# A four-layer graph network on one core: the edge records' way into src order, by scattered records and by one-hot products

## The chip, the cores and the metric

The kernel runs on one core of one Trainium2 chip. The metric is the device time of one execution in microseconds (us); lower is better. Three executions of the kernel before took 4338.33, 4344.05 and 4345.88 us.

## What is computed

A graph of 3125 nodes with 256 features and 53,125 edges (`src`, `dst`, 16 attributes and a weight each; `dst` is sorted in the inputs) goes through four layers, each on the rectified layer norm of x and added back to x:

```python
def _L0_gnn_ref(seq, edge_row, edge_col, edge_vals, W, bias):
    seq_fts = jnp.einsum('ni,oi->no', seq, W)
    messages = edge_vals[:, None] * seq_fts[edge_col]
    out = jax.ops.segment_sum(messages, edge_row, num_segments=N_NODES)
    return jax.nn.relu(out + bias)
...
h = jnp.maximum(_layernorm(x, axis=-1), 0.0)
x = x + _L0_gnn_ref(h, src, dst, edge_weight, L0_gnn_W, L0_gnn_bias)      # edge_row=src, edge_col=dst
h = jnp.maximum(_layernorm(x, axis=-1), 0.0)
x = x + _L1_gnn_ref(h, edge_index_t, ...)      # attention over edges, summed by dst
h = jnp.maximum(_layernorm(x, axis=-1), 0.0)
x = x + _L2_gnn_ref(h, edge_index, ...)        # GAT, summed by dst
h = jnp.maximum(_layernorm(x, axis=-1), 0.0)
x = x + _L3_gnn_ref(h, edge_index, edge_attr_16, ...)   # relu([h_src, h_dst, attr] W1 + b1) W2 + b2, summed by src
```

Layers 0 and 3 sum over `src`, layers 1 and 2 over `dst`. So two orders of the edges are needed: by the tile of `dst` (the inputs' own order, since `dst` is sorted) and by the tile of `src` (a tile is 128 nodes; there are 25). In each order the edges of a tile fill whole chunks of 128 places; 440 chunks in all (`NC`).

## The kernel before

The program is a list of phases. Each is a block in which the five engines run their own instruction lists, and the next block begins when all have ended. The phases that matter here:

- **Set-up** (`setup_phase`). The edges lie as 125 partitions x 425 columns (`EP`, `EC`). VectorE compares each edge's src tile with the 25 tile numbers in one operation of 10,625 elements (L258), counts (L262), and TensorE adds up the counts over partitions. `places_in_buckets` then runs 25 prefix scans (L118), multiplies by the comparison (L120), and reduces (L121) to `pos_b`: the place of each edge in src order. ScalarE copies weight, 16 attributes and `dst` into records `fields_b` of 19 numbers (`RB`), and the DRAM table `rec_b` is filled with the values of an empty place.
- **Scatter** (`scatter_phase`). For each of the 425 columns, ScalarE copies the column's places and records into a ring of five (L372, L373), and the POOL queue issues an indirect DMA that writes 125 records of 76 bytes to their rows of `rec_b` (L384). The ring is free again when the DMA has landed. Beside it TensorE turns the weights of five matrices, VectorE takes the layer norm's statistics (L736, L741), the counts of `dst` tiles (L415, L417), the tile of each chunk in both orders (L432, L436) and the row starts (L440 to L449).
- **Sort by dst** (`sort_by_dst_phase`) runs only if `dst` is out of order; here it is a branch that is not taken.
- **Orders** (`load_orders_phase`). The POOL queue gathers the rows of `dst` and `src` in dst order (L634, L637), VectorE makes keys and lanes of them, SyncE writes the keys to DRAM and reads them back (L645, L652); the three last numbers of every record of `rec_b` come back as `rec_b_sb` (L642), and VectorE copies them to `dst_at`, `lane_b` and `weight` (L717 to L719). ScalarE writes the first layer's normed rows `h` (L677), which SyncE stores as `h_table` at the end (L669).
- **Layer 0's sum** (`sum_phase`, 110 groups of 4 chunks): the POOL queue gathers the `h` rows named by `dst_at` (L977), ScalarE weights them (L1560), VectorE makes the one-hot of `lane_b` (L1598), TensorE multiplies (L1584), VectorE adds (L1608).
- **Projections** p0 and p1 (`project_phase`, 26 node tiles each) with the statistics of a norm between them. The POOL queue has nothing to do in these phases.
- Layer 3's message phase alone reads the attributes from `rec_b` (its group of 5 chunks at a time).

What sets the order is the order in which each engine's list is written, and semaphores between engines; there is no scheduler. Loops over rounds are register loops (`rounds`).

## Time and profile before

| | us |
|---|---|
| median of three executions | 4344.05 |
| the profiled execution, by the clock of the runs | 4339.47 |
| its span in the profile | 4337.7 |
| set-up, to the first instruction of the scatter phase | 101.3 |
| scatter phase and the branch behind it | 101.3 to 766.2 |
| orders phase, to the first gather of layer 0 | 766.2 to 861.9 |
| layer 0's sum | 861.9 to 1432.9 |
| p0 | 1432.9 to 1469.6 |
| p1 | 1483.1 to 1562.4 |

| engine | busy, share of the span |
|---|---|
| PE | 2574.7 us, 59% |
| DVE | 2737.7 us, 63% |
| ACT | 1868.6 us, 43% |
| POOL | 2294.6 us, 53% |

The engine names are the profile's: PE is TensorE, DVE VectorE, ACT ScalarE, POOL GpSimd, SP SyncE; PEld is TensorE's loading of weights. An engine's duration includes the time in which it is held up inside an instruction. "idle before" tells how long an engine stood still before an instruction, and what released it. For a DMA that POOL issues, the POOL row is the time in which POOL builds it; the landing comes later. The share of busy time over the whole span says little here: the first 862 us are another program than the rest.

### The profile page before, as it was taken

How to read it: one execution, taken by the hardware profiler on the slowest of the kernel's cores; microseconds unless marked ns; L12 is line 12 of the kernel's file. 1: busy time of each engine (PE TensorE's matmuls, PEld its weight loads, DVE VectorE, ACT ScalarE, POOL GpSimd, SP SyncE). 2: the span in 40 equal slices, each digit the busy share in tenths (PEclk: the TensorE clock that was granted, in tenths of full speed). 3: DMA queues.
4: the chain of work that ended last, by engine and by line, in shares of the span. 5: the costliest groups of instructions: out<-in, count | busy, mean ns of one | idle time of the engine just before them, and what ended most of it. 6: DMA issues, size and time to landing. Idle time of an engine off the chain costs nothing. (4 is left out here: it accounts for less than half of the span.)

```text
span 4337.7 us, 60867 instructions
## 1 busy us (share of the span) xinstructions
PE 2574.7 (59%) x9833; PEld 1593.1 (37%) x9879; DVE 2737.7 (63%) x5762; ACT 1868.6 (43%) x5072; POOL 2294.6 (53%) x2227
## 2 busy tenths in 40 slices
PE   0000000055555767787775477777368999999798
PEld 0000000034333445565553344444124444444465
DVE  7800000255555659999986777777867888888545
ACT  0122222133333235655550366666214777777421
POOL 0877777177777036666640377777103555555200
PEclk9999999977777889998998787787679999999899
DMA  4111111933333256666651344444224666666500
GB/s 126 10 7 7 7 7 7 67 105 102 103 103 103 36 173 200 189 198 187 196 146 47 93 123 122 122 121 121 19 104 142 178 174 176 175 174 178 156 0 30
DMA packets 342121, 470.51 MB, mean 108 GB/s; under 512 B 163843, under 2 KB 247616, under 8 KB 341930
## 3 DMA queue, kind: packets, MB, share of 16 engines
q0 software_dynamic: 127648, 356.11, 30.5%
q1 hardware_dynamic: 209777, 106.07, 10.5%
q10 hardware_dynamic: 4640, 7.73, 0.5%
q8 instruction: 18, 0.29, 0.0%
q14 instruction: 38, 0.31, 0.0%
HBM read 426.33 MB, written 43.22 MB: 108 GB/s over the span
## 5 line engine op out<-in xcount | busy, mean ns | idle before, releaser
L1864 POOL DMA_INDIRECT x_nodes<-dst_table,m_idx x440 | 416.5, 946 | 585.4 <-ACT m_idx L1872 294.3
L1110 POOL DMA_INDIRECT l_gathered<-value_key_table,l_idx x448 | 452.2, 1009 | 374.5 <-ACT l_idx L1122 154.4
L384 POOL DMA_INDIRECT rec_b<-row_b,at_b x425 | 527.9, 1242 | 229.7 <-ACT row_b L373 120.0
L1110 POOL DMA_INDIRECT l_gathered<-xl_table,l_idx x448 | 468.7, 1046 | 336.5 <-ACT l_idx L1122 192.3
L977 POOL DMA_INDIRECT l_gathered<-h_table,l_idx x440 | 417.3, 948 | 225.8 <-issue 112.5
L1584 PE MATMUL l_ps_sums<-l_values,l_is_lane 128*128 128x257 f32 x880 | 322.3, 529 | 325.3 <-ACT l_values L1560 325.3
L1966 PE MATMUL m_ps_sums<-x_nodes 128*128 128x512 f32 x880 | 467.1, 613 | 9.9 <-ACT x_nodes L1895 4.4
L1953 PE MATMUL m_ps_hidden<-src_parts,m_lane_is 128*128 x880 | 417.3, 556 | 5.1 <-issue 3.7
L1381 DVE TENSOR_TENSOR sums<-sums,l_ps_sums 128x264 f32 (+1 forms) x896 | 377.6, 421 | 52.8 <-PE l_ps_sums L1246 22.6
L1246 PE MATMUL l_ps_sums<-l_values,l_is_lane 128*128 128x272 f32 x896 | 349.5, 529 | 101.5 <-issue 51.9
L1246 PE MATMUL l_ps_sums<-x_nodes 128*128 128x264 f32 x896 | 285.2, 432 | 157.0 <-DVE sums L1381 80.0
L1584 PEld LDWEIGHTS l_ps_sums<-l_values,l_is_lane 128*128 128x128 f32 x880 | 220.4, 262 | 426.8 <-issue 291.3
L686 PE MATMUL ps_order_turn<-ident,lane_rows_f 110*128 110x110 f32 x4 | 1.0, 404 | 623.6 <-DVE lane_rows_f L706 623.6
L2033 DVE TENSOR_TENSOR x_nodes<-x_nodes,m_ps_hidden 128x512 f32<-128x512 f32 x440 | 302.4, 687 | 103.0 <-PE m_ps_hidden L1956 80.1
L1923 ACT ACTIVATE x_nodes<-x_nodes 128x512 f32<-128x512 f32 x440 | 277.6, 631 | 189.5 <-DVE x_nodes L2033 184.5
L451 DVE RECIPROCAL rstd<-dev 128x26 f32<-128x26 f32 x1 | 0.3, 317 | 551.1 <-ACT dev L376 551.1
L1608 DVE TENSOR_TENSOR sums<-sums,l_ps_sums 128x257 f32 x440 | 186.2, 423 | 237.1 <-PE l_ps_sums L1584 233.2
L372 ACT COPY at_b<-pos_b 125x1 int32 (+1 forms) x425 | 81.3, 191 | 580.3 <-DMA rec_b<-row_b,at_b 524.8
L2015 DVE TENSOR_TENSOR sums<-sums,m_ps_sums 128x512 f32 x440 | 300.3, 682 | 2.6 <-PE m_ps_sums L1966 1.2
L1216 PE MATMUL l_ps_rows<-query,wvkq 128*128 x896 | 263.5, 413 | 28.2 <-DVE l_ps_scan L1508 23.6
L1246 PEld LDWEIGHTS l_ps_sums<-l_values,l_is_lane 128*128 128x128 f32 x896 | 188.1, 243 | 188.3 <-issue 83.9
L1246 PEld LDWEIGHTS l_ps_sums<-x_nodes 128*128 128x128 f32 x896 | 170.8, 205 | 232.2 <-DVE sums L1381 118.5
(321 smaller groups left out, 5606.5 us busy)
## 6 DMA issues: line engine op xcount, KB each, us to landing
l_lane_row<-lane_rows_a SPq DMA_DIRECT2D x224, 128.0 KB, 3.4
m_lane_row<-lane_rows SPq DMA_DIRECT2D x88, 160.0 KB, 3.8
l_gathered<-value_key_table,l_idx POOLq DMA_INDIRECT x448, 3.9
l_gathered<-xl_table,l_idx POOLq DMA_INDIRECT x448, 2.8
l_gathered<-h_table,l_idx POOLq DMA_INDIRECT x440, 2.7
x_nodes<-dst_table,m_idx POOLq DMA_INDIRECT x440, 3.8
rec_b<-row_b,at_b POOLq DMA_INDIRECT x425, 2.7
value_key_table<-p_slots SPq DMA_DIRECT2D x26, 256.0 KB, 2.0
```

What stands on the lines that cost most here:

```text
L384: pool.indirect_dma_start(k.rec_b, bass.IndirectOffsetOnAxis(at_b[:, j:j + 1], 0), row_b[:, j, :], None).then_inc(s_done[j], 16)
L977: pool.indirect_dma_start(gathered[:, u, j, :], None, table, bass.IndirectOffsetOnAxis(idx[:, u, j:j + 1], 0)).then_inc(s_landed[u], 16)
L1110: pool.indirect_dma_start(gathered[:, c, j, :], None, table, bass.IndirectOffsetOnAxis(idx[:, c, j:j + 1], 0))\
L1246: nc.tensor.matmul(ps_sums[:, BANK[q % 2][j], 0:sum_w], is_lane[:, q, j, :], values[:, q, j, :], start=True, stop=True).then_inc(s_sums, 1)
L1381: nc.vector.tensor_tensor(to, to, ps_sums[:, BANK[q % 2][j], 0:sum_w], ALU.add).then_inc(s_added, 1)
L1584: nc.tensor.matmul(ps_sums[:, G * u + j, 0:width], is_lane[:, u, j, :], values[:, u, j, :], start=True, stop=True).then_inc(s_sums, 1)
L1864: pool.indirect_dma_start(gathered[:, c, :], None, table, bass.IndirectOffsetOnAxis(idx[:, u, j:j + 1], 0))\
L1923: nc.scalar.activation(gathered[:, m, :], gathered[:, m, :], ACT.Relu).then_inc(s_hidden, 1)
L1953: nc.tensor.matmul(ps_hidden[:, j, :], lane_is[:, u, j, :], parts[:, at(tile, 1), part, :].rearrange("p o d -> p (o d)"), start=(part == 0 ...
L1966: nc.tensor.matmul(ps_sums[:, m % 2, :], is_lane[:, m % ring, :], gathered[:, m % ring, :], start=True, stop=True).then_inc(s_ps_sums, 1)
L2015: nc.vector.tensor_tensor(to, to, ps_sums[:, m % 2, :], ALU.add).then_inc(s_sums, 1)
L2033: nc.vector.tensor_tensor(gathered[:, m % ring, :], gathered[:, m % ring, :], ps_hidden[:, j, :], ALU.add).then_inc(s_added, 1)
```

## The change

1. **Layout.** The edges lie as 128 partitions x 415 columns (`EF`) plus one column of 5 edges (`REST`): `EB` = 416 columns.
2. **Set-up.** 25 comparisons of 416 elements each and 25 scans (started at zero) alternate on VectorE. The last column of the scans is the count. 25 masked additions (`running` + first place, times the comparison) follow, and TensorE sums their results over tiles by 25 float32 products with the identity into `ps_pos`, as they come. VectorE makes of it the place `pos_i`, its chunk `pos_chunk` and its lane `pos_lane`, and four values of each edge: weight in two parts (a rounded one and what is left), dst, and lane in the src tile plus 1. The attributes are loaded unchanged into SBUF. `rec_b` now has rows of 16 numbers (64 bytes).
3. **Products in place of scattered numbers.** `place_phase` makes the tables `weight`, `dst_at` and `lane_b` in PSUM. Per edge column and per value, one product adds the outer product of the lane's one-hot times the value (128 x 128) and the chunk's one-hot (128 x 440), both of type F32R. 416 columns x 4 values are 1664 products, written as 52 turns of two groups of four columns. In each group VectorE makes the lanes' one-hots and multiplies them with the values; ScalarE makes the chunks' one-hots by |x - c| and 1 - that, rectified, for 7 of 8 columns and VectorE for the eighth.
4. **The scatter.** Only attributes are scattered, straight from SBUF and without copies by ScalarE, with eight DMAs in flight: 312 columns in `place_phase`, 36 during p0 and 68 during p1 (`LATE`), where a POOL block is new.
5. **The orders' work** (row gathers of dst and src after the 130th scatter, keys, lanes, `new_node`, lowest flags), the statistics, the weights' turns, `h` and its store, row by row, are spread over the 52 turns. The tiles of chunks are reduced from 110 x 4 rows and turned by TensorE, in place of L432 and L436. The phases `scatter_phase` and `load_orders_phase` are gone; the branch of the sort comes before `place_phase`.

The core of the diff:

```diff
-RB = EA + 3
+EF = E // P
+EB = EF + 1
+REST = E - EF * P
+LATE = (36, 68)
+EN = EB - sum(LATE)
...
-                nc.vector.tensor_tensor(is_tile[:, :, :], tile_f[:, :].unsqueeze(1).to_broadcast([EP, TR, EC]), ...
-                nc.vector.tensor_reduce(counts[:, :], is_tile[:, :, :], AX_X, ALU.add).then_inc(s_counts, 1)
+                edges_in(0)
+                for t in range(TR):
+                    if t + 1 < TR:
+                        edges_in(t + 1)
+                    dve.wait_ge(s_is, t + 1)
+                    nc.vector.tensor_tensor_scan(running[:, t, :], zeros_c[:, :], is_tile[:, t, :], 0.0, ALU.add,
+                                                 ALU.add).then_inc(s_run, 1)
...
-                dve.wait_ge(s_rec, 2)
-                places_in_buckets(nc, step, is_tile[:, :, :], running[:, :, :], first_f[:, :], zeros_c[:, :],
-                                  pos_f[:, :], k.pos_b[:, :])
+                for t in range(TR):
+                    nc.vector.scalar_tensor_tensor(running[:, t, :], running[:, t, :], first_f[:, t:t + 1], is_tile[:, t, :],
+                                                   ALU.add, ALU.mult).then_inc(s_masked, 1)
...
+                for t in range(TR):
+                    pe.wait_ge(s_masked, t + 1)
+                    ins = nc.tensor.matmul(ps_pos[:, :], k.ident[:, :], running[:, t, :], start=(t == 0), stop=(t == TR - 1))
...
+def scatter_columns(pool, k, first, last, pos, attr, offset, s_done, begun=0):
+    for n, c in enumerate(range(first, last)):
+        rows = REST if c == EF else P
+        j, turn = (begun + n) % len(s_done), (begun + n) // len(s_done)
+        if turn:
+            pool.wait_ge(s_done[j], 16 * turn)
+        pool.indirect_dma_start(k.rec_b, bass.IndirectOffsetOnAxis(pos[0:rows, c - offset:c - offset + 1], 0),
+                                attr[0:rows, c - offset, :], None).then_inc(s_done[j], 16)
...
+            @block.gpsimd
+            def _(pool):
+                scatter_columns(pool, k, 0, START_COLUMN, k.pos_i, k.attr, 0, s_done)
+                pool.wait_ge(s_start, 1)
...
+                scatter_columns(pool, k, START_COLUMN, EN, k.pos_i, k.attr, 0, s_done, begun=START_COLUMN)
+                all_scattered(pool, EN, s_done)
...
+                def chunks(g, n):                                    # scalar
+                    u, c = g % 2, C4 * g
+                    if g >= 2:
+                        act.wait_ge(s_placed, g - 1)
+                    for j in range(n):
+                        ins = nc.scalar.activation(places[:, u, j, :], k.chunk_ids[:, :], ACT.Abs,
+                                                   bias=k.pos_chunk[:, c + j:c + j + 1], scale=-1.0)
+                    ins.then_inc(s_far, 1)
+                    act.wait_ge(s_far, g + 1)
+                    nc.scalar.activation(places[:, u, 0:n, :], places[:, u, 0:n, :].bitcast(F32), ACT.Relu, bias=1.0,
+                                         scale=-1.0).then_inc(s_near, 1)
...
+                        for j in range(C4):                          # tensor
+                            for v in range(V):
+                                ins = nc.tensor.matmul(ps_place[:, bank[v], 0:NC], lanes[:, u, v, j, :], places[:, u, j, :],
+                                                       start=(first and u == 0 and j == 0 and v != 1),
+                                                       stop=(last and u == 1 and j == C4 - 1 and v != 0))
+                        ins.then_inc(s_placed, 1)
...
+                def lanes_of(g):                                     # vector
+                    u, c = g % 2, C4 * g
+                    if g >= 2:
+                        dve.wait_ge(s_lanes, g - 1)
+                    nc.vector.tensor_tensor(is_lane[:, u, :, :], k.lane[:, :].unsqueeze(1).to_broadcast([P, C4, P]),
+                                            k.pos_lane[:, c:c + C4].unsqueeze(2).to_broadcast([P, C4, P]),
+                                            ALU.is_equal).then_inc(s_is, 1)
+                def valued(g):
+                    u, c = g % 2, C4 * g
+                    if g >= 2:
+                        dve.wait_ge(s_placed, g - 1)
+                    dve.wait_ge(s_is, g + 1)
+                    nc.vector.tensor_tensor(lanes[:, u, :, :, :], is_lane[:, u, :, :].unsqueeze(1).to_broadcast([P, V, C4, P]),
+                                            k.values[:, :, c:c + C4].unsqueeze(3).to_broadcast([P, V, C4, P]),
+                                            ALU.mult).then_inc(s_lanes, 1)
...
+                for i in range(TURNS):
+                    lanes_of(2 * i)
+                    valued(2 * i)
+                    lanes_of(2 * i + 1)
+                    same_chunk(i)
+                    valued(2 * i + 1)
...
-        k.rec_b = nc.dram_tensor("rec_b", ((NC + G) * P, RB), F32).ap()
+        k.rec_b = nc.dram_tensor("rec_b", (NC * P, EA), F32).ap()
...
-                scatter_phase(nc, k, a)
                 sort_by_dst_phase(nc, k)
-                load_orders_phase(nc, k, h_table)
+                place_phase(nc, k, a, h_table)
...
-                project_phase(nc, k, "p0", KC, D, k.w0, copy_rows, add_relu, setup=keep_degree)
+                project_phase(nc, k, "p0", KC, D, k.w0, copy_rows, add_relu, setup=keep_degree,
+                              late=(EN, EN + LATE[0]))
```

The order on two engines, as the built programs have it. POOL before, from the end of the set-up: five scatters, then a loop of five (84 rounds), each behind a wait on ScalarE's copy.

```order
L384 DMA rec_b<-row_b,at_b 56832x19 x5
L66 UNCONDITIONAL_BRANCH
L66 ISA
L384 DMA rec_b<-row_b,at_b 56832x19
L382 REGISTER_ALU
```

POOL in the change, the whole of `place_phase` and the new blocks in p0 and p1 (`attr_rows` and `late_attr` are the attributes in SBUF):

```order
L372 DMA rec_b<-attr_rows,pos_i 56320x16 x130
L502 DMA dst_rows<-by_dst_dst,start_of_row 110x128 x4
L505 DMA src_rows<-by_dst_src,start_of_row 110x128 x4
L372 DMA rec_b<-attr_rows,pos_i 56320x16 x182
...
L1174 DMA l_gathered<-h_table,l_idx 128x256 x8
...
L372 DMA rec_b<-late_attr,late_pos 56320x16 x36
...
L372 DMA rec_b<-late_attr,late_pos 56320x16 x68
```

The scatters have moved past the whole of layer 0's sum for 36 and 68 columns, and the row gathers stand in the middle of the rest.

DVE in the change, the third and fourth turns of `place_phase` (`place_is_lane` are the lanes' one-hots, `place_lanes` these times the values, `place_chunks` the chunk's one-hot):

```order
L600 TENSOR_TENSOR place_is_lane<-lane,pos_lane 128x512
L609 TENSOR_TENSOR place_lanes<-place_is_lane,edge_values 128x2048
L600 TENSOR_TENSOR place_is_lane<-lane,pos_lane 128x512
L617 TENSOR_SCALAR place_chunks<-chunk_ids,pos_chunk 128x440
L609 TENSOR_TENSOR place_lanes<-place_is_lane,edge_values 128x2048
L657 TENSOR_SCALAR dst_tile_i<-dst_r 125x425
L658 CAST dst_tile<-dst_tile_i 125x425
L600 TENSOR_TENSOR place_is_lane<-lane,pos_lane 128x512
L609 TENSOR_TENSOR place_lanes<-place_is_lane,edge_values 128x2048
```

What stood alone on DVE beside the scatter before (statistics, counts, tables) now stands between such turns; each turn has four `TENSOR_TENSOR` whose two inputs are both in SBUF.

ACT in the change, one turn of `place_phase`:

```order
L517 ACTIVATE place_chunks<-chunk_ids,pos_chunk 128x440 x4
L521 ACTIVATE place_chunks<-place_chunks 128x1760
L517 ACTIVATE place_chunks<-chunk_ids,pos_chunk 128x440 x3
L521 ACTIVATE place_chunks<-place_chunks 128x1320
```

The 850 small copies that ACT made for the scatter are gone from its list, and 52 such turns stand in their place.

## Rows read from the trace of the kernel before

**Rows 1.** The page: POOL's busy tenths in 40 slices of 108 us.

```profile
POOL 0877777177777036666640377777103555555200
```

**Rows 2.** Stretches: us, PE, PEld, DVE, ACT, POOL busy, PEclk, DMA share, GB/s.

```profile
300.00:500.00 200.00, 0.00 (x0) 0.00 (x0) 0.00 (x0) 41.29 (x269) 159.12 (x135) 1.00 0.11 7
950.00:1000.00 50.00, 29.74 (x80) 20.05 (x80) 25.66 (x79) 18.59 (x51) 37.82 (x41) 0.73 0.35 105
3500.00:3550.00 50.00, 49.27 (x170) 23.46 (x172) 43.17 (x76) 37.77 (x89) 27.25 (x29) 1.00 0.63 176
```

**Rows 3.** Timeline of the set-up: start us, us, engine, line, operation.

```profile
45.11 24.98 DVE L118 TENSOR_TENSOR_SCAN running<-zeros_c,first_f,is_tile 125x425 f32<-125x425 f32 x25 [14.01 <-ACT fields_b L226]
...
101.29 0.19 ACT L372 COPY at_b<-pos_b 125x1 int32<-125x1 int32 x1 [55.25 <-PEq L165]
```

**Rows 4.** The scatters, line L384: min/median/max ns, first and last start; who waited.

```profile
L384 POOL DMA_INDIRECT rec_b<-row_b,at_b x425: 1182/1187/12198, 102.7 to 761.0; - x142
...
  ACT at_b L372: 524.8, 417
```

**Rows 5.** Timeline, DVE operations and scatters side by side.

```profile
130.49 11.23 DVE L415 TENSOR_TENSOR is_dst_tile<-dst_tile,tile_ids 125x10625 bf16<-125x10625 f32 x1
130.58 12.20 POOL L384 DMA_INDIRECT rec_b<-row_b,at_b  x1 [0.30 <-issue]
...
198.67 1.19 POOL L384 DMA_INDIRECT rec_b<-row_b,at_b  x1 [0.31 <-issue]
198.76 2.90 DVE L432 TENSOR_TENSOR past<-chunk_ids,ends_a 1x2640 f32<-1x2640 f32 x1
...
200.16 2.56 POOL L384 DMA_INDIRECT rec_b<-row_b,at_b  x1 [0.30 <-issue]
```

**Rows 6.** The scatters from 160 to 211 us: count, busy, mean ns, idle.

```profile
L384 POOL DMA_INDIRECT rec_b<-row_b,at_b x28 | 45.3, 1619 | 8.5 <-issue 7.9 <-ACT row_b L373 0.6
```

**Rows 7.** Timeline of the orders phase.

```profile
768.73 1.01 POOL L634 DMA_INDIRECT dst_rows<-by_dst_dst,start_slots  x1 [0.30 <-issue]
...
849.20 0.39 SPq L669 DMA_DIRECT2D h_table<-h  x1
```

**Rows 8.** The gathers of layer 0, line L977, 128 rows each.

```profile
L977 POOL DMA_INDIRECT l_gathered<-h_table,l_idx x440: 942/946/1008, 861.9 to 1419.7; - x147
```

**Rows 9.** DVE groups from 100 to 860 us, by shape.

```profile
L725 DVE TENSOR_TENSOR new_node<-key_rows 128x3612 f32<-128x3612 f32 x1 | 3.9, 3922 | 18.5 <-DMA key_rows<-keys_in_row 18.5
...
L709 DVE TENSOR_SCALAR own_rows<-lane_rows_f 110x512 f32<-110x512 f32 x1 | 0.4, 427 | 0.0
```

**Rows 10.** ACT: four scalings in the timeline; two groups by shape.

```profile
888.80 1.70 ACT L1560 ACTIVATE l_values<-l_gathered,weight 128x256 f32<-128x256 f32 x4
...
L1133 ACT ACTIVATE x_nodes<-x_nodes 128x512 f32<-128x512 f32 x112 | 70.6, 630 | 3.6
...
L1895 ACT ACTIVATE x_nodes<-x_nodes 128x640 f32<-128x640 f32 x88 | 64.8, 737 | 2.9
```

**Rows 11.** PE: layer 0 at low and full clock; line L1966 of the message phase.

```profile
890.75 3.79 PE L1584 MATMUL l_ps_sums<-l_values,l_is_lane 128*128 128x257 f32 x8 [1.88 <-ACT l_values L1560]
...
900.87 2.00 PE L1584 MATMUL l_ps_sums<-l_values,l_is_lane 128*128 128x257 f32 x8 [1.45 <-ACT l_values L1560]
...
L1966 PEld LDWEIGHTS m_ps_sums<-x_nodes x880: 186/189/353, 3308.9 to 4066.4; 128*128 128x128 f32 x176
L1966 PE MATMUL m_ps_sums<-x_nodes x880: 592/592/1222, 3308.9 to 4066.8; 128*128 128x512 f32 x176
```

**Rows 12.** Timeline: the ends of p0 and p1.

```profile
1432.92 0.71 ACT L2149 COPY p_rows<-sums 128x256 f32<-128x256 f32 x2 [4.53 <-PEq L1546]
...
1469.20 0.42 DVE L2156 SCALAR_TENSOR_TENSOR x_nodes<-p_spare,x_nodes 128x256 f32<-128x256 f32 x1
...
1483.09 1.09 ACT L2112 ACTIVATE p_rows<-x_nodes,shift,rstd 128x256 f32<-128x256 f32 x2 [1.10 <-PEq L790]
...
1562.35 0.40 SPq L2059 DMA_DIRECT2D x_table<-x_nodes  x1
```

More of the change, by code:

```diff
@@ new lines, in place_phase @@
+        src_f, dst_f, lane_f, own, keys = (room([CR, CQ, P]) for _ in range(5))
+        no_key = sb("no_key", [1, (NCB - NC) * P + 2], F32)
+        lane_h = sb("lane_rows_h", [CR, CQ, P], BF16)
+        no_lane = sb("no_lane", [1, (NCB - NC) * P], BF16)
+        key_rows = sb("key_rows", [P, NS, P + 2], F32)
+        lowest = sb("lowest", [P, 2, NS], F32)
+        ps_place = tmp.enter_context(nc.psum_tensor("ps_place", [P, 3, 512], F32))
+        ps_w = tmp.enter_context(nc.psum_tensor("ps_w", [P, KC, KC, P], F32))
@@ new lines, in place_phase @@
+        ps_total = tmp.enter_context(nc.psum_tensor("ps_dst_total", [P, TR], F32))
+        ps_tiles = tmp.enter_context(nc.psum_tensor("ps_tiles", [1, 512], F32))
+        ps_turn = tmp.enter_context(nc.psum_tensor("ps_order_turn", [P, 2, CQ, P], F32))
+        s_is, s_lanes, s_far, s_near, s_same, s_placed = (
+            new_semaphore(f"s_place_{n}") for n in ("is", "lanes", "far", "near", "same", "placed"))
+        s_done = [new_semaphore(f"s_scattered{j}") for j in range(8)]
+        s_w, s_rows, s_turn, s_kept = (new_semaphore(f"s_w_{n}") for n in ("raw", "rows", "turned", "kept"))
@@ new lines, in _ @@
+                with nc.allow_non_contiguous_dma(reason="a few hundred numbers"):
+                    sp.dma_start(k.lowest.rearrange("n s b -> b n s"), lowest[0:SB, :, :]).then_inc(s_lowest_out, 16)
+                sp.wait_ge(s_lowest_out, 16)
+                for n, (passes, first) in enumerate(((k.passes_on, 1), (k.passes_back, 0))):
+                    sp.dma_start(passes[:, :, first:first + SB], k.lowest[n:n + 1, :, :]).then_inc(s_lowest_out, 16)
+                for t in range(LOWEST_AT + 4 - ROWS_AT, T):
+                    store(t)
@@ L390, in _, with turn @@
             @block.tensor
             def _(pe):
+                bank = (0, 0, 1, 2)
+                def turn(i, first, last):
+                    for u in range(2):
+                        g = 2 * i + u
+                        pe.wait_ge(s_lanes, g + 1)
+                        pe.wait_ge(s_near, g + 1)
+                        if u == 1:
+                            pe.wait_ge(s_same, i + 1)
+                        for j in range(C4):
[4 more added lines that the diff above has]
+                        ins.then_inc(s_placed, 1)
@@ L392, in _, with turns @@
+                def turns(first, last):
+                    with pe.Fori(first, last) as i:
+                        turn(i, False, False)
+                turn(0, True, False)
+                turns(1, WEIGHTS_AT)
                 pe.wait_ge(s_w, 16 * len(turned))
@@ L840, in project_phase @@
         s_beside = sem("beside")
+        s_late = [sem(f"late{n}") for n in range(8)] if late else None
         s_kept = [sem(f"kept{u}") for u in range(2)]
```

667 lines of the change are left out of this document (375 added, 292 removed).

## Prediction

> **What bounds the kernel now.** I went from the page's slices to stretches, then to the timeline of the first 862 us, and last to the groups that price the new work. The slices show POOL at seven tenths through the first seven of them while all else is nearly still [rows 1]; 300 to 500 us has 135 scatters, ACT at a fifth and PE and DVE at nothing [rows 2]. So the 425 scatters set the time from 101.3 to 764 us. A scatter takes POOL 1.19 us, 0.30 us pass before the next, and ACT waits 525 us in all for landings before it may refill the ring of five [rows 4]: 425 in 663 us is 1.56 us each, of which 1.49 is POOL alone. Landings are almost hidden, the builder of DMAs is not. Ahead of that stands a set-up whose last 56 us, from the scans on, are DVE's alone [rows 3], behind it 96 us of orders (766.2 to 861.9), much of it waiting for small transfers to land. The whole edit lies in the 862 us before layer 0's first gather [rows 8] and in p0 and p1.
>
> **Set-up.** It ended at 101.3. Now: keys and two casts until 7 us; 25 scans of 1.00 us [rows 3] with 25 comparisons of 0.38 us (my reading of an operation of this kind, 0.427 us for 512 elements [rows 9], for 416), 35 us; sums over partitions and the short chain, 4 us: 46. Then 25 masked additions on DVE (0.6 us each, at 1.04 ns per element [rows 9]) are hidden behind PE's 25 float32 products of 416 columns. A pass over 257 columns is 0.25 us at full clock and 0.47 at what I read as the half clock [rows 11], two passes per product, so 0.8 or 1.5 us: 20 to 38 us. Six operations on the result take 2.7 us. The end is at 69 to 87; I take 76, as PE runs without pause there and the stretch with PE at 98% has clock 1.00 [rows 2]. With the untaken branch and two block changes, place_phase begins at 79.
>
> **The turns.** Per turn on ACT: four scalings of 256 columns take 1.70 us, 0.425 each; 512 to 640 columns is 630 to 737 ns, 0.84 ns per column [rows 10]. So 0.58 us at 440 columns, seven are 4.1; the two rectifications of 1760 and 1320 are 1.7 and 1.3; with its waits on its own results 7.3 us. On DVE: two multiplications of 2048 elements at 2.3 us, two comparisons of 512 at 0.65, one of 440 at 0.4 [rows 9]: 6.3 us. On PE: a chunk of the message phase takes 757.5/440 = 1.72 us [rows 11] and holds two F32R and one bfloat16 product of 512 columns and two float32 passes of 512, each 0.50 us by layer 0's rate. That leaves 0.72 us for the three, 0.24 each, 0.21 for 440 columns and 6.7 us for 32. If the bfloat16 one were free it would be 0.31 each. Three engines near 7 us: 52 turns are 380 us by ACT (393 with the 26 rows of h), and DVE's own sum is 330 plus 64 for the moved statistics, counts and tables. Those come in lumps that two buffers can't smooth, so the turns end between 394 and 457 us; I take 430.
>
> **POOL in place_phase** is what I expect to end last. It has 312 scatters and 8 gathers. The new scatter has 128 rows in place of 125; the orders' gathers of 110 rows take 1.01 us [rows 7], layer 0's of 128 rows 0.946 [rows 8], the old scatters of 125 rows 1.19. The price doesn't rise with rows, nor with bytes (a layer 0 row has 1024, a record 76). I take the row with the same 128: 0.95 + 0.30 = 1.25 us, and keep 1.49 as the other end. 320 x 1.25 = 400 us.
>
> To this comes what DVE takes from POOL. A DVE operation with both inputs in SBUF ran from 130.49 to 141.72, and the scatter begun at 130.58 took 12.20 us: until that operation's end and 1.06 more. A scatter begun just before the 2.90 us operation of 198.76 took its usual 1.19, the one begun within it 2.56 [rows 5]. So a scatter needs something early in its life that such an operation holds to its end, and DVE is not slowed in return. Between 160 and 211 us, 28 scatters average 1.619 us in place of 1.187 [rows 6], 12.1 us lost over seven such operations: 1.73 each, their length less 1.17. In a turn the two multiplications of 2.3 us lose 1.1 to 1.3 each and the short comparisons about 0.15: 130 to 150 us over 52 turns; 140. With the last landing and the block's ends 5: place_phase lasts 400 + 140 + 5 = 545 us, and the turns' 430 are hidden in it. The row gathers stand behind the 130th scatter, which comes at about 215 us, so DVE stops for them at turn 28; POOL scatters unhindered meanwhile, and this changes no sum. The orders' 96 us are hidden too, since the last of that work comes in turn 41.
>
> So place_phase ends at 79 + 545 = 624, and with 2 us to the next block's first gather layer 0 begins at 626 in place of 862: 236 us less.
>
> **p0 and p1** have no POOL work that could hide more: p0 lasts from 1432.9 to 1469.6, p1 from 1483.1 to 1562.4 [rows 12]. 36 scatters are 45 us, 2 for being held by L2156 (two SBUF inputs), 3 for landing: 50 against 37, 13 more. 68 are 85 and 3: 88 against 79, 9 more. Together 22. At 1.49 us a scatter it would be 22 and 25. Reading attributes in rows of 64 bytes, not 76, is of the same 64 useful bytes: nothing.
>
> **Sum.** 4339.5 (the profiled execution; 2 of it outside its span) - 236 + 22 = 4125.5. The median shown is 4.6 above that execution, so I say 4130.
>
> **Rivals.**
> - *POOL is not held.* The new inputs are spread over groups by zero strides, and perhaps what held POOL was the single size of those operations. Then place_phase is the turns' 430 and 5 us, layer 0 begins at 516, and 346 - 22 = 324 less: 4016, with the 4.6 about 4020. Against: three rows show the hold, also at 2.90 us [rows 5], and those inputs were spread too. The Trainium skill (SBUF — State Buffer, Who interferes with whom) says that a VectorE operation with two SBUF inputs holds only GpSimd work that reads SBUF, and infers that descriptor generation, which writes, is not stopped by it; by that rule the time would be this rival's. The 12.20 us row is against it.
> - *The hold goes both ways.* If a DVE operation waited in turn for a scatter being built, the two would add up: 52 x 5.9 = 307 us of such operations and 320 x 0.95 = 304, together 611, and 5 for the ends: layer 0 at 697, 165 - 22 less: 4197, about 4200. The Trainium skill (the same section) has the pair held by whichever starts first, for the whole instruction. The operation at 198.76 kept its 2.90 us beside a scatter already begun, which speaks against it.
> - *A scatter still costs 1.49 us.* 477 + 135 + 5 = 617, layer 0 at 698, 164 less, p0 and p1 47 more: 4223, about 4227.
> - *PE bounds the turns*, each product behind its own weight load (0.19 us [rows 11]): 0.40 us, 1664 of them are 666, place_phase 671: layer 0 at 752, 110 - 22 less: 4252, about 4256. For: PE has never run such a stream here. Against: a message chunk of 1.72 us has no room for that.
> - *Slower.* The same exposed loads while PE's clock is low half the time: with the half clock's factor 3.79/2.00 [rows 11], 0.58 us a product, 965 us; layer 0 begins at 1051, and the kernel takes 4339.5 + 189 + 22 = 4551, about 4555. It decides from 0.45 us a product on: (862 - 22 - 79 - 7)/1664. The stretch of layer 0 with PE at 60% had clock 0.73 [rows 2], so a starved PE is possible; a PE that bounds is not starved, which is why I give it little.
>
> **Chances.** Forecast 0.47, not held 0.22, 1.49 us 0.12, both ways 0.06, PE bound 0.09, slower 0.04. A change below 0.2% (9 us) can't be told from none; no case lies there, and I leave 0.01 for it. Faster 0.95. The forecast's own range, with the set-up from 69 to 87, loss from 106 (each multiplication loses only 2.3 - 1.25) to 190 (a scatter caught at random, 1.65 of 2.3 us), is 4090 to 4190. For 8 in 10 it takes in the unheld case and the 1.49 us one and leaves out PE's cases: 4000 to 4230.
>
> **What the changed profile would show.** The first attribute scatter near 80 us; scatters of 0.95 us at the least and a mean of 1.3 to 1.5 in place_phase, with long ones that end about 0.8 us after a multiplication of line L609; POOL still scattering when PE's products have ended, and for some 100 us then at 1.25 us each; turns of 7 to 8 us; products spaced at 0.21 us. p0 about 50 us, p1 about 88, each with a POOL DMA as its last event. If POOL is done before PE, or if the minimum of a scatter is 1.19 us, the step on POOL was wrong; if products are spaced over 0.3 us, the one on PE.

## The result, and the profile after

The changed kernel takes 4147.39 us (median of 4 runs, 4144.75 to 4149.89), the kernel before on the same chip 4343.83: a ratio of 0.955 with a 95% interval of 0.9533 to 0.9566, so 196 us or 4.5% faster. The forecast was 4130, its range 4000 to 4230. The profiled execution took 4144.75 us, 4142.7 of it its span.

The page's slices of the changed kernel, to set beside [rows 1]:

```profile
PE   4887804556567477877754677776089999999798
POOL 3888876777766566666502777774005555555100
```

POOL is still busy for eight tenths of the first slices, but PE now works beside it. The 0 in PE's sixth slice (518 to 621 us) is a stretch in which POOL scatters alone. The timeline of the set-up (start us, us, engine, line, operation):

```profile
7.00 0.35 DVE L288 TENSOR_SCALAR is_tile<-tile_f 128x416 bf16<-128x416 f32 x1
7.27 1.02 DVE L295 TENSOR_TENSOR_SCAN running<-zeros_c,is_tile 128x416 f32<-128x416 f32 x1
8.20 0.35 DVE L288 TENSOR_SCALAR is_tile<-tile_f 128x416 bf16<-128x416 f32 x1
...
40.97 19.11 PE L274 MATMUL ps_pos<-running,ident 128*128 128x416 f32 x50
```

The comparison begins 0.09 us before the scan ahead of it is over, and the scan 0.08 us before its comparison is: a pair takes 1.20 us, where the two durations add up to 1.37. The 25 products on PE take 19.11 us. The first scatter starts at 67.42 us. This is what became of the scatters, and of layer 0's gathers, which begin when the phase is over, in the view of their lines (min/median/max ns, first and last start), beside [rows 4] and [rows 8]:

```profile
L372 POOL DMA_INDIRECT rec_b<-attr_rows,pos_i x312: 954/959/4152, 67.4 to 627.1; - x156
...
L1174 POOL DMA_INDIRECT l_gathered<-h_table,l_idx x440: 940/946/1006, 637.2 to 1195.8; - x147
```

Layer 0 begins at 637.2 in place of 861.9, 224.7 us earlier. A scatter by itself is 0.96 us and 0.30 more until the next. How much longer it gets in the turns, the timeline shows from 124 to 134 us, beside [rows 5]:

```profile
124.51 2.27 DVE L609 TENSOR_TENSOR place_lanes<-place_is_lane,edge_values 128x2048 fp32r<-128x2048 f32 x1
124.70 2.91 POOL L372 DMA_INDIRECT rec_b<-attr_rows,pos_i  x1 [0.30 <-issue]
...
127.92 0.96 POOL L372 DMA_INDIRECT rec_b<-attr_rows,pos_i  x1 [0.30 <-issue]
128.14 2.29 DVE L609 TENSOR_TENSOR place_lanes<-place_is_lane,edge_values 128x2048 fp32r<-128x2048 f32 x1
129.18 2.08 POOL L372 DMA_INDIRECT rec_b<-attr_rows,pos_i  x1 [0.30 <-issue]
...
131.37 2.27 DVE L609 TENSOR_TENSOR place_lanes<-place_is_lane,edge_values 128x2048 fp32r<-128x2048 f32 x1
131.56 2.91 POOL L372 DMA_INDIRECT rec_b<-attr_rows,pos_i  x1 [0.31 <-issue]
```

The three scatters that start 0.19, 1.04 and 0.19 us into a multiplication end 0.83 us after it; the one that starts 0.22 us ahead of one keeps its 0.96. The multiplications keep 2.27 to 2.29 us. In the stretches (length; PE, PEld, DVE, ACT, POOL busy; PEclk; DMA share; GB/s) the end of the phase stands apart:

```profile
300.00:500.00 200.00, 157.37 (x709) 134.92 (x708) 153.19 (x127) 163.04 (x221) 168.55 (x104) 0.91 0.19 33
520.00:628.00 108.00, 0.00 (x0) 0.00 (x0) 1.70 (x3) 0.00 (x0) 82.08 (x86) 0.52 0.03 7
```

Until 520 four engines share the work, then POOL scatters alone for 108 us at 1.26 us each. The timeline at p0 and p1, beside [rows 12]:

```profile
1208.98 0.71 ACT L2348 COPY p_rows<-sums 128x256 f32<-128x256 f32 x2 [4.68 <-PEq L1743]
...
1255.96 0.96 POOL L372 DMA_INDIRECT rec_b<-late_attr,late_pos  x1 [0.31 <-issue]
...
1274.45 1.09 ACT L2309 ACTIVATE p_rows<-x_nodes,shift,rstd 128x256 f32<-128x256 f32 x2 [1.09 <-PEq L980]
...
1359.90 0.87 POOL L372 DMA_INDIRECT rec_b<-late_attr,late_pos  x1 [0.31 <-issue]
1368.09 0.39 SPq L2256 DMA_DIRECT2D x_table<-x_nodes  x1
```

From p0's start to p1's it is 65.5 us where it was 50.2 (the statistics between them included), and p1 lasts 93.6 us where it was 79.3. Together 29.6 us longer, and 224.7 - 29.6 is the 195 by which the span shrank.

### The profile page after: what moved, and what is told of

Same layout as the page of the kernel before. It is cut to its first block and busy times, and to the rows that moved or that the text cites. A ratio compares the mean times of both kernels' runs of the same rounds, so it can differ in the third digit from the quotient of the medians.

```text
span 4142.7 us, 62541 instructions
## 1 busy us (share of the span) xinstructions
PE 2971.9 (72%) x11557; PEld 1935.1 (47%) x11603; DVE 2977.0 (72%) x6088; ACT 2092.9 (51%) x4688; POOL 2320.8 (56%) x2219
## 5 line engine op out<-in xcount | busy, mean ns | idle before, releaser
L372 POOL DMA_INDIRECT rec_b<-attr_rows,pos_i x312 | 453.7, 1454 | 158.1 <-issue 158.1
L552 PE MATMUL ps_place<-place_chunks,place_lanes 128*128 128x440 f32 x1664 | 366.1, 377 | 89.4 <-DVE place_lanes L609 45.2
L552 PEld LDWEIGHTS ps_place<-place_chunks,place_lanes 128*128 128x128 f32 x1664 | 318.5, 195 | 135.8 <-issue 60.7
L2230 DVE TENSOR_TENSOR x_nodes<-x_nodes,m_ps_hidden 128x512 f32<-128x512 f32 x440 | 302.6, 688 | 102.3 <-PE m_ps_hidden L2153 79.3
L517 ACT ACTIVATE place_chunks<-chunk_ids,pos_chunk 128x440 fp32r<-128x440 f32 x364 | 212.1, 650 | 120.6 <-PE ps_place L552 68.6
```

The lines of the kernel that those rows point to most:

```text
L372: pool.indirect_dma_start(k.rec_b, bass.IndirectOffsetOnAxis(pos[0:rows, c - offset:c - offset + 1], 0), attr[0:rows, c - offset, :], None ...
L552: ins = nc.tensor.matmul(ps_place[:, bank[v], 0:NC], lanes[:, u, v, j, :], places[:, u, j, :], start=(first and u == 0 and j == 0 and v != 1),
L2230: nc.vector.tensor_tensor(gathered[:, m % ring, :], gathered[:, m % ring, :], ps_hidden[:, j, :], ALU.add).then_inc(s_added, 1)
```

## The experiments

Kernels that ran together are compared with the kernel before on the same chip: it took 4347.4 us beside two_inputs, psum_input, psum_lanes and psum_late, 4353.5 beside early_rows, late1, rows125 and bytes76, 4345.9 beside psum_29_68, short_only and rows_mixed, and 4351.25 beside before120. psum_lanes, psum_late and psum_29_68 are medians of four executions; every other experiment, and the kernel before beside the second group and beside before120, is a single one.

### What holds a scatter

**two_inputs** adds twenty multiplications behind DVE's final copies, into buffers that nobody needs any more:

```diff
                 step(nc.vector.tensor_copy(k.weight[:, :], ps_place[:, 0, 0:NC]))
+                for _ in range(20):
+                    step(nc.vector.tensor_tensor(lanes[:, 0, :, :, :], is_lane[:, 0, :, :].unsqueeze(1).to_broadcast([P, V, C4, P]),
+                                            k.values[:, :, 0:C4].unsqueeze(3).to_broadcast([P, V, C4, P]), ALU.mult))
```

> Twenty more multiplications of 2048 elements with both inputs in SBUF, one behind the other on DVE, after its final copies (519.9 us in the trace of the change), while POOL has 108 us of scatters left at 1.26 us each. Theory (such an operation holds a scatter that starts within it until its end and 0.83 us more): one scatter fits per operation, 2.33 us in place of 1.26, so 20 x 1.07 = 21 us: the last scatter of place_phase ends at about 649 in place of 628, the kernel takes about 21 us more than the change's 4145. Rival (scatters are long in place_phase for another reason: landings, the ring, the reads of attributes beside PE and ACT): the scatters stay at 1.26 us, last end 628, time as the change's within 3 us.

**psum_input** has the same twenty, whose first input is in PSUM (the edit against two_inputs):

```diff
-is_lane[:, 0, :, :].unsqueeze(1).to_broadcast([P, V, C4, P]),
+ps_w[:, :, :, :].rearrange("p i o q -> p (i o) q").unsqueeze(1).to_broadcast([P, V, C4, P]),
```

> The same twenty multiplications at the same place, of the same size, but with one input read from PSUM (a bank that TensorE no longer uses), the other from SBUF. Theory (it takes two inputs in SBUF): scatters stay at 0.96 us + 0.30, last end 628, the kernel as the change within 3 us. Rival (any long operation of DVE holds a scatter, whatever it reads): as two_inputs, last end near 649 and about 21 us more.

two_inputs took 4168.39 us, psum_input 4146.79. The timeline of two_inputs:

```profile
522.11 11.60 DVE L787 TENSOR_TENSOR place_lanes<-place_is_lane,edge_values 128x2048 fp32r<-128x2048 f32 x5
522.60 2.63 POOL L372 DMA_INDIRECT rec_b<-attr_rows,pos_i  x1 [0.30 <-issue]
525.53 2.02 POOL L372 DMA_INDIRECT rec_b<-attr_rows,pos_i  x1 [0.30 <-issue]
527.86 2.02 POOL L372 DMA_INDIRECT rec_b<-attr_rows,pos_i  x1 [0.30 <-issue]
```

And of psum_input:

```profile
520.67 46.47 DVE L787 TENSOR_TENSOR place_lanes<-ps_w,edge_values 128x2048 fp32r<-128x2048 f32 x20
521.17 0.96 POOL L372 DMA_INDIRECT rec_b<-attr_rows,pos_i  x1 [0.30 <-issue]
522.44 0.96 POOL L372 DMA_INDIRECT rec_b<-attr_rows,pos_i  x1 [0.30 <-issue]
```

One scatter per multiplication, 2.33 us in place of 1.26, 21.6 us in all; with one input in PSUM nothing at all, though DVE is as busy (46.47 us both times, so scatters don't slow DVE either). So for this operation it is not that DVE is busy, nor for how long, but that both of its inputs are in SBUF. The Trainium skill (SBUF — State Buffer, Who interferes with whom) says that a VectorE instruction with two SBUF inputs contends with GpSimd instructions that read SBUF, and that one with at most one SBUF input, outside the 2-port perf modes, does not contend with GpSimd; both runs agree. Its inference that descriptor generation is not stopped by such a tensor_tensor, since it needs only the write interface, is contradicted by the 2.02 us rows.

### The hold taken away

**psum_lanes** keeps the one-hot lanes and the row of lane numbers in PSUM. The banks come free because the orders' transposes use the banks of the weights and of the tables' tiles once these are done:

```diff
-        is_lane = sb("place_is_lane", [P, 2, C4, P], F32)
-        ps_total = tmp.enter_context(nc.psum_tensor("ps_dst_total", [P, TR], F32))
-        ps_tiles = tmp.enter_context(nc.psum_tensor("ps_tiles", [1, 512], F32))
-        ps_turn = tmp.enter_context(nc.psum_tensor("ps_order_turn", [P, 2, CQ, P], F32))
+        ps_spare = tmp.enter_context(nc.psum_tensor("ps_tiles", [P, 512], F32))
+        is_lane = tmp.enter_context(nc.psum_tensor("place_is_lane", [P, 2, C4, P], F32))
+        lane = tmp.enter_context(nc.psum_tensor("ps_lane", [P, P], F32))[:, :]
+        ps_total, ps_tiles_r = ps_spare[:, NC:NC + TR], ps_spare[0:1, 0:NC]
+        ps_turn = (ps_w[:, :, :, :].rearrange("p i o q -> p (i o) q"), ps_spare[:, :].rearrange("p (i q) -> p i q", q=P))
...
-                    nc.vector.tensor_tensor(is_lane[:, u, :, :], k.lane[:, :].unsqueeze(1).to_broadcast([P, C4, P]),
+                    nc.vector.tensor_tensor(is_lane[:, u, :, :], lane.unsqueeze(1).to_broadcast([P, C4, P]),
...
+                step(nc.vector.tensor_copy(lane, k.lane[:, :]))
                 for i in range(TURNS):
```

> The one-hot lanes (is_lane) and the row of lane numbers are kept in PSUM, so that neither the comparison nor the valued multiplication of a turn has two inputs in SBUF; banks for it come free by putting the orders' transposes into banks that are done. Theory: the mean scatter falls from 1.45 to about 0.97 us, POOL is done at 65 + 312 x 1.26 + 10 = 470, the stall of 22 us before L698 goes since the row gathers come at 229, the turns end near 498 and bound the phase: layer 0's first gather near 508 in place of 637, the kernel near 4017, ratio to the kernel before 0.925. Rival (the hold has another cause, or reading PSUM makes the multiplications so slow that DVE bounds): scatters stay at 1.45, or turns reach 9 us: time within 30 us of the change's 4147.

**psum_late** is psum_lanes with

```diff
-LATE = (36, 68)
+LATE = (26, 60)
```

> psum_lanes with LATE = (26, 60) in place of (36, 68): 18 columns more in place_phase, where POOL then has some 28 us to spare, and 18 fewer beside the projections. Theory: place_phase stays bound by the turns; p0 falls back from about 51 to about 38 us (26 scatters are 33 us, less than its 36.7 without any), p1 from 93 to about 80 (60 are 76 us): 25 us less than psum_lanes. Rival (place_phase is still bound by POOL): 18 x 1.26 = 23 us come back there and nothing is gained.

**psum_29_68** is psum_lanes with

```diff
-LATE = (36, 68)
+LATE = (29, 68)
```

> psum_lanes with LATE = (29, 68): seven columns more in place_phase, 9 us, which is what POOL had to spare there in its trace (last scatter over at 480.8, layer 0's first gather at 499.4, of which some 9.5 are the last landing and the block's end). Theory (each scatter costs 1.26 to 1.3 us wherever POOL bounds, nothing where the turns do): place_phase as long as in psum_lanes, p0 9 us shorter: 9 us less than psum_lanes, 2 to 3 us less than psum_late. Rival (the spare time was less): the same as psum_late or psum_lanes within 2 us.

psum_lanes took 4006.31 us, ratio 0.9219 (0.9203 to 0.9234); psum_late 4000.03, 0.9202 (0.9187 to 0.9218); psum_29_68 4001.49, 0.9210 (0.9195 to 0.9225). The scatters of psum_lanes, in the groups from 64 to 640 us and in the timeline of the same stretch of turns:

```profile
L372 POOL DMA_INDIRECT rec_b<-attr_rows,pos_i x312 | 305.5, 979 | 160.6 <-issue 158.3 <-DMA rec_b<-attr_rows,pos_i 2.3
```

```profile
125.67 0.96 POOL L372 DMA_INDIRECT rec_b<-attr_rows,pos_i  x1 [0.30 <-issue]
126.93 0.96 POOL L372 DMA_INDIRECT rec_b<-attr_rows,pos_i  x1 [0.30 <-issue]
```

The same group of the changed kernel:

```profile
L372 POOL DMA_INDIRECT rec_b<-attr_rows,pos_i x312 | 453.7, 1454 | 158.1 <-issue 158.1
```

148 us of scatter time are gone. POOL is done at 480.8, the products end at 495.7, and layer 0 begins at 499.4, 138 us earlier: now the turns bound the phase, and 141 us of the time are saved. (508 and 4017 us were expected, with 10 us from the last product to layer 0's first gather; it took 3.7.)

The scatters of psum_lanes are not all free. Two of them stand out:

```profile
369.26 3.91 DVE L722 TENSOR_TENSOR new_node<-key_rows 128x3612 f32<-128x3612 f32 x1
369.55 4.46 POOL L372 DMA_INDIRECT rec_b<-attr_rows,pos_i  x1 [0.30 <-issue]
...
379.36 2.38 POOL L372 DMA_INDIRECT rec_b<-attr_rows,pos_i  x1 [0.31 <-issue]
379.58 2.03 DVE L726 TENSOR_SCALAR new_node<-new_node 128x3612 f32<-128x3612 f32 x1
```

The first operation compares two inputs in SBUF, and its scatter ends 0.84 us behind it, as in the turns. The second has a single input, and still the scatter that began 0.22 us ahead of it took 1.42 us more than 0.96 and ended 0.13 us behind it; it is the same in psum_late, psum_29_68 and short_only (0.12 us behind). This operation goes over 3612 elements in 2.03 us, where the comparison of as many takes 3.91. So two inputs in SBUF are what makes the multiplication hold a scatter, but not the only thing that can; which operations with one input do was not tried.

psum_late and psum_29_68 tell what a late scatter costs. psum_late put 18 columns back: layer 0 came at 515.1, since POOL was then the last again (its scatters end at 504.5), p0 got 13.0 us shorter and p1 10.4. Its expectation had 28 us to spare in place_phase; there were 9, because I had set POOL's end at 470 (480.8 measured: the first scatter comes 3 us later, and from it to the last one's end it is 412.5 us where I had 403) and left the 9 us from the last scatter to layer 0's first gather out of it. With seven columns (psum_29_68) layer 0 stays at 499.8 and p0 begins and ends as expected, 9.4 us shorter; yet the kernel is only 5 us faster, 4 us being lost behind p1, which I can't place. Between the three, 4006, 4001 and 4000 us, the intervals overlap: what is shown is that the unheld kernel beats the change by 3.5% (0.9219 / 0.955 is 0.965), not which LATE is best.

**short_only** is psum_lanes with the comparison reading the row of lane numbers from SBUF again:

```diff
-                    nc.vector.tensor_tensor(is_lane[:, u, :, :], lane.unsqueeze(1).to_broadcast([P, C4, P]),
+                    nc.vector.tensor_tensor(is_lane[:, u, :, :], k.lane[:, :].unsqueeze(1).to_broadcast([P, C4, P]),
```

> psum_lanes with the row of lane numbers read from SBUF again: of a turn's operations only the two comparisons of 512 elements (0.69 us) have two inputs in SBUF. Theory (a short operation holds a scatter as a long one does, only for less: about 0.15 us each on average, as the prediction had it): 104 x 0.15 = 16 us, the mean scatter of place_phase rises from 0.979 to about 1.03, the last one ends near 497, layer 0's first gather comes near 506 and the kernel takes 6 us more than psum_lanes. Rival (an operation of 0.69 us is too short to hold one): mean 0.98, last end 481, no difference.

It took 4006.45 us. Its scatters average 1003 ns, 7.4 us more in all, and the last ends 10 us later, at 490.7; layer 0 begins at 500.1. A comparison of 0.69 us costs 0.09 us, not 0.15, and the turns still hide that. So of the 148 us that PSUM took away, 10 are the comparisons' and 138 the multiplications': 1.33 each, a little above the 1.1 to 1.3 of the forecast.

### What is on the path

**early_rows** is the change with

```diff
-    START_COLUMN = 130
+    START_COLUMN = 100
```

> The change with START_COLUMN = 100 in place of 130: the gathers of rows stand behind the 100th scatter, so DVE doesn't stop for them. Theory (POOL bounds place_phase and each of DVE's operations costs it the same wherever it stands): the 22 us stall before L698 is gone and the products end near 498 in place of 520, but the last scatter still ends within 3 us of 628 and the kernel takes the change's 4145. Rival (the stall is on the path): 22 us less, about 4123.

**late1** is the change with

```diff
-LATE = (36, 68)
+LATE = (1, 1)
```

> The change with LATE = (1, 1) in place of (36, 68): 102 scatters go from beside the projections into place_phase. Theory (the hold is a cost per operation of DVE, and place_phase's tail is POOL alone): they are added to the tail at 1.26 us each, 128.5 us; p0 and p1 fall back by 14 each to their lengths before; 100 us more than the change, about 4245, with the last scatter of place_phase near 756. Rival (the hold is a share of every scatter in the phase, 1.45 + 0.30 each): 102 x 1.75 = 178, 150 us more, about 4295. If p0 and p1 don't fall back: 128 more.

early_rows took 4153.28 us, 200 less than the kernel before beside it, where the change has 196 less. Its span is 8.5 us longer than the change's, but on a chip where the kernel before takes 10 us more. The products end at 496 in place of 520 and the last scatter starts at 627.2, as expected: the 21.6 us stall of DVE was covered, and taking it away gives nothing.

late1 took 4255.89, 102.6 more than early_rows on that chip. The last scatter starts at 756.9; with the first 1.2 us later than in the change that is 128.6 us more for 102 scatters, 1.26 each. p0 and p1 fell back by 13.0 and 13.4 us against early_rows (first late scatter to p1's first, and from there to layer 1's first gather). The hold is a price per operation of DVE, not a share of each scatter: what comes behind the turns costs the bare 1.26. Putting 102 scatters beside the projections is thus worth 103 us of the change's gain.

### Why a scatter costs 0.96 and not 1.19

**rows125** lets every scatter of the change take 125 rows:

```diff
-        rows = REST if c == EF else P
+        rows = REST if c == EF else 125
```

> Every scatter takes 125 rows of its column in place of 128 (the last three edges of each column are left out of the table of attributes); nothing else is changed. It asks why a scatter fell from 1.19 to 0.96 us. If the number of rows does it (125 against 128), the unheld scatter takes 1.19 us, p0 and p1 and the tail of place_phase grow with it: 0.23 x 416 = 96 us more at most, about 4230. If the record's 76 bytes or the source's layout did it, it stays at 0.96 and the kernel takes 4145.

**bytes76** sends 19 numbers per row to a table of its own (`rec_19`, NC * P rows of 19 numbers in DRAM):

```diff
-        pool.indirect_dma_start(k.rec_b, bass.IndirectOffsetOnAxis(pos[0:rows, c - offset:c - offset + 1], 0),
-                                attr[0:rows, c - offset, :], None).then_inc(s_done[j], 16)
+        at = max((c - offset) * EA - 3, 0)
+        pool.indirect_dma_start(k.rec_19, bass.IndirectOffsetOnAxis(pos[0:rows, c - offset:c - offset + 1], 0),
+                                attr[:, :, :].rearrange("p c a -> p (c a)")[0:rows, at:at + 19], None).then_inc(s_done[j], 16)
```

> Every scatter writes records of 19 numbers, 76 bytes, into a table of its own, at the same positions, with 128 rows (the table that layer 1 reads keeps its zeros, so the attributes are left out of the result). If the record's size made the old scatter cost 1.19 us, the unheld scatter rises to 1.19 here and the kernel to about 4230; if it was the 125 rows, it stays at 0.96 and the kernel takes about 4145. If both stay at 0.96, it was something else of the old kernel (the staged rows, the ring of ACT).

rows125 took 4235.78 us, 82.5 more than early_rows beside it; bytes76 4156.24. The scatters of rows125, by their line:

```profile
L372 POOL DMA_INDIRECT rec_b<-attr_rows,pos_i x312: 1182/1187/4376, 68.5 to 694.2; - x156
L372 POOL DMA_INDIRECT rec_b<-late_attr,late_pos x104: 870/1187/1403, 1273.8 to 1446.3; - x104
```

And those of bytes76 in place_phase:

```profile
L373 POOL DMA_INDIRECT rec<-attr_rows,pos_i x312: 954/959/4147, 66.9 to 626.6; - x156
```

125 rows cost 1187 ns, the old kernel's price [rows 4]; place_phase's last scatter starts 67 us later than in early_rows, and p0 and p1 together take 20 us more. 76 bytes change nothing (959 ns, as in the change). So 125 rows cost more than 128.

**rows_mixed** lets the late scatters take 13 numbers of rows in turn:

```diff
-        rows = REST if c == EF else P
+        rows = REST if c == EF else P if first < EN else (128, 127, 126, 124, 120, 112, 110, 96, 80, 65, 64, 32, 16)[n % 13]
```

> The change, with the late scatters taking 128, 127, 126, 124, 120, 112, 110, 96, 80, 65, 64, 32 and 16 rows in turn (eight of each; the other edges of those columns are left out of the table of attributes). It reads the builder's time against the number of rows, since 125 rows took 1.19 us and 128 took 0.96. If multiples of 16 are the cheap ones: 112, 96, 80, 64, 32 and 16 at 0.96 or below, all others dearer, 127 and 126 near 1.2. If only a full 128 is cheap: 112 to 120 near 1.1 to 1.2 and falling with the number. If the price depended on the total and nothing else, 127 would be 0.96.

It took 4157.73 us. The timeline of p1 shows the 13 in that order:

```profile
1279.11 0.99 POOL L372 DMA_INDIRECT rec_b<-late_attr,late_pos  x1 [18.37 <-issue]
1280.40 2.54 POOL L372 DMA_INDIRECT rec_b<-late_attr,late_pos  x1 [0.30 <-issue]
1283.25 0.99 POOL L372 DMA_INDIRECT rec_b<-late_attr,late_pos  x1 [0.31 <-issue]
1284.55 1.31 POOL L372 DMA_INDIRECT rec_b<-late_attr,late_pos  x1 [0.30 <-issue]
1286.16 0.99 POOL L372 DMA_INDIRECT rec_b<-late_attr,late_pos  x1 [0.30 <-issue]
1287.45 0.94 POOL L372 DMA_INDIRECT rec_b<-late_attr,late_pos  x1 [0.30 <-issue]
1288.70 0.99 POOL L372 DMA_INDIRECT rec_b<-late_attr,late_pos  x1 [0.30 <-issue]
1289.99 0.91 POOL L372 DMA_INDIRECT rec_b<-late_attr,late_pos  x1 [0.30 <-issue]
1291.21 0.91 POOL L372 DMA_INDIRECT rec_b<-late_attr,late_pos  x1 [0.30 <-issue]
1292.42 0.92 POOL L372 DMA_INDIRECT rec_b<-late_attr,late_pos  x1 [0.30 <-issue]
1293.65 0.92 POOL L372 DMA_INDIRECT rec_b<-late_attr,late_pos  x1 [0.30 <-issue]
1294.87 0.86 POOL L372 DMA_INDIRECT rec_b<-late_attr,late_pos  x1 [0.30 <-issue]
1296.04 0.85 POOL L372 DMA_INDIRECT rec_b<-late_attr,late_pos  x1 [0.30 <-issue]
```

None of the three expectations holds: 126 and 120 rows are 0.99, 124 are 1.31, 127 are 2.54. What orders them is the number of rows divided by its largest divisor that is not above 16: 127 for 127, 31 for 124, 25 for 125, 10 for 110, 9 for 126, 8 for 128 and 120, 7 for 112, 6 for 96, 5 for 80 and 65, 4 for 64, 2 for 32, 1 for 16. The times fall with it, some 0.013 us for each; only 120 and 128 (0.99 here, and 0.96 in the change) stand a little high. The Trainium skill (DMA: Bandwidth & Descriptors, Why a DMA increments its semaphore by 16 and not by 1) has the transfer spread over the largest number of DMA engines up to 16 that divides its rows, and 127 rows put on a single one. The trace agrees with that divisor, and shows one thing more: POOL's own time to build grows with the quotient, which by that rule is the number of rows per engine. That the spread is the cause is argued; no view here shows which engine took which row.

**before120** is the kernel before, with 120 of the 125 rows in each scatter:

```diff
-                        pool.indirect_dma_start(k.rec_b, bass.IndirectOffsetOnAxis(at_b[:, j:j + 1], 0),
-                                                row_b[:, j, :], None).then_inc(s_done[j], 16)
+                        pool.indirect_dma_start(k.rec_b, bass.IndirectOffsetOnAxis(at_b[0:120, j:j + 1], 0),
+                                                row_b[0:120, j, :], None).then_inc(s_done[j], 16)
```

> The kernel before, with each of its 425 scatters taking 120 of its 125 rows (five edges of each column are left out: their records stay zero). It asks how much of the change's gain is the count of rows. Theory (the builder's time follows the rows, by rows_mixed 0.99 us for 120 against 1.19 for 125, and POOL bounds the old phase too): 425 x 0.20 = 85 us less than the kernel before, about 4260, and the records phase ends near 679 in place of 764. Rival (the old phase is bound by ACT's staging and the ring of five, not by the builder): the scatters get shorter, but their spacing stays at 1.56 us and the time at 4344.

It took 4279.71 us, 71.5 less than the kernel before. Its scatters:

```profile
L384 POOL DMA_INDIRECT rec_b<-row_b,at_b x425: 989/993/10827, 103.4 to 682.9; - x142
...
  ACT row_b L373: 196.8, 311
```

993 ns each as expected, and one every 1.37 us where it was 1.55: the spacing fell by nearly all of the 0.19 us that the builder lost. The page's group of the kernel before and that of before120:

```profile
L384 POOL DMA_INDIRECT rec_b<-row_b,at_b x425 | 527.9, 1242 | 229.7 <-ACT row_b L373 120.0
L384 POOL DMA_INDIRECT rec_b<-row_b,at_b x425 | 447.8, 1054 | 231.6 <-ACT row_b L373 196.8
```

POOL is busy for 80 us less, and its idle time is as long as before, though more of it is put down to ACT's staging. So the theory holds and the rival does not: from the first scatter's start to the last one's, 78.8 us of the 82 that 425 builds of 0.19 us make are gained. Layer 0 begins only 71.1 us earlier, since from the last scatter's end to the orders phase it is now 11.4 us where it was 4.1; that loss I can't place. Set against the change: with 125 rows it would be 82.5 us slower, and some 71 of its 196 us could probably have been had by laying the old edges out over 128 partitions (before120 leaves edges out, but 416 columns of 128 hold them all); that kernel was not run.

## Why the prediction was right

The forecast's case came true and its rivals did not: POOL ends place_phase last, held by DVE and not holding it, at 0.96 us a scatter, with PE far from its bound. The rival without a hold was psum_lanes's time: it gave about 4020, and 4006 was measured, for a kernel that needs another edit to get there. The slower case needed 0.45 us a product; by the page they take 0.22 (366.1 us for 1664), and PE waits 89.4 us for DVE and ACT in between:

```profile
L552 PE MATMUL ps_place<-place_chunks,place_lanes 128*128 128x440 f32 x1664 | 366.1, 377 | 89.4 <-DVE place_lanes L609 45.2
```

Term by term, against the trace of the change:
- *The set-up* was to end at 76 and place_phase to begin at 79; it began at 64.8. The 35 us of scans and comparisons were 30, since pairs overlap, and the 25 products took 19.1 us, below the 20 of the range's low end. 14 us too late.
- *The turns* were put at 430 us and took 455, 21.6 of them the stall before L698; 433 without. An undisturbed turn is 7.7 us where ACT's own sum is 7.1; eleven of the 52 take over 9 us, with the moved work or the stall in them.
- *POOL.* Scatter 1.25, measured 1.26: 4 us over 320. The hold was put at 140 us and cost 157: 138 for the multiplications (1.33 each), 10 for the comparisons (0.09, put at 0.15), and 9 that remain in psum_lanes too (412.5 us from its first scatter to its last one's end, against 312 x 1.26 + 8 x 1.31), 2.3 of them waits for a landing and 4.9 the two new_node operations shown above (3.5 and 1.4), which I had left out of the hold; under 2 us are left. Of the terms on the path this is the one sized wrong by most, 17 us. The low end of its range, 106, should be 109 (104 x 1.05).
- *The stall* of DVE was said to change no sum; early_rows shows it. The 130th scatter "at about 215 us" was a slip: by the forecast's own prices it is 219 us behind the phase's start, 298 on the trace's clock. The gathers behind it began at 313.9.
- *The ends.* The first scatter came 2.6 us behind the phase's start, and from the last one's end to layer 0's gather it took 9.2 us, not 7. Layer 0 at 637.2 and not 626 is then -14.2 + 2.6 + 20.6 + 2.2 = +11.2.
- *p0 and p1* were put at 13 and 9 us more and cost 15.3 and 14.3. p1's last scatter ends at 1360.8 and the store of x_table begins at 1368.1: 7.3 us where I had allowed 3, an unexplained size. 8 us more.

11.2 and 7.6 make the 19 us by which 4125.5 fell short of 4144.75. The right price of a scatter was the choice that mattered most (1.49 would have given 4227), and it was made by the nearest row, 128 rows in layer 0. That was partly luck. The sentence beside it, that the price doesn't rise with rows or bytes, was right for bytes and wrong for rows: the price runs from 0.85 us for 16 rows to 2.54 for 127, by how the number divides. The three numbers of rows that I had compared fit this rule: 110 rows (10 by the quotient) 1.01 us, 128 (8) 0.946, 125 (25) 1.19. Had the new layout been one of 127 rows, "the nearest row" would have been off by 1.6 us a scatter. The chances given add up to 1.01, not 1.

No run splits the whole 196 us between the layout, the moved scatters and the products: rows125 and late1 each take one part away from the change, and what the one-hot products alone are worth was not measured.

## What to carry to other kernels

Where GpSimd issues the DMAs that set the time, look at each long VectorE operation beside them for two inputs in SBUF, and at what scatters do beside fast ones with a single input: moving one input to PSUM cost nothing here and gave 141 us. Give an indirect DMA a number of rows that stays small when divided by its largest divisor up to 16 (128, 120, 112), not one like 127, a prime. An engine that stalls beside the bound, like DVE's 21.6 us here, is not worth an edit until the bound is gone.

## What the runs showed of the hardware that I had not expected

- The time that POOL takes to build an indirect DMA does not simply rise with its rows: 0.85 us for 16, 0.92 for 64, 0.99 for 126, 1.19 for 125, 1.31 for 124, 2.54 for 127.
- A held scatter ends 0.83 us behind the end of DVE's operation. One that starts 0.22 us ahead of the operation is untouched (0.96 us), one that starts 0.19 us behind its start takes 2.91.
- One operation with a single input, the `TENSOR_SCALAR` over 3612 elements in 2.03 us, holds a scatter too, even one that starts 0.22 us ahead of it: 2.38 us, to 0.13 us behind the operation's end (psum_lanes).
- DVE's multiplication takes 2286 ns whether one input comes from PSUM or both from SBUF (237.8 us for 104 in either kernel).
